# Moving a finished attention output by transfers instead of transposes, with the division after it

## What was changed

For all units but the last, the turn to tokens, the division there and the turn back are replaced. The four rows of sums move to 128 partitions of 16 columns each (`dcol`), VectorE inverts them there, they are stored to DRAM and spread over the 64 partitions of the group (`oden`); the output rows move by four transfers to their places in `oT`; GpSimd multiplies `oT` by `oden`, once for two groups. The loads of the query stack are split over units g=1 and g=2, and the key loads into pairs, with the new transfers between. The last unit is still turned, divided and turned back, one half of the channels only.

```diff
+            def move_attn(u):
+                vb, g = u // G, u % G
+                sp.wait_ge(s_osb, u + 1)
+                for j in range(4):
+                    sp.dma_start(dcol[32 * j:32 * (j + 1), :],
+                                 osb[32 * j + HD:32 * j + HD + 1, :].rearrange("a (n q) -> a n q", q=16)).then_inc(s_dcol, 16)
+                if g == 0 and vb > 0:
+                    sp.wait_ge(s_pj, 2 * vb)
+                p0 = g % 2 * 64
+                for j in range(4):
+                    sp.dma_start(oT[p0 + HD * j:p0 + HD * (j + 1), g // 2, :], osb[32 * j:32 * j + HD, :]).then_inc(s_omove, 16)
+
+            def store_sums(u):
+                sp.wait_ge(s_dinv, u + 1)
+                if u > 0:
+                    sp.wait_ge(s_omove, 80 * u + 64)
+                sp.dma_start(d_scr.rearrange("j (n q) -> (j n) q", q=16), dcol[:, :]).then_inc(s_dst, 16)
+
+            def spread_sums(u):
+                g = u % G
+                sp.wait_ge(s_dst, 16 * (u + 1))
+                if g % 2 == 0 and u > 0:
+                    sp.wait_ge(s_on, u // 2)
+                p0 = g % 2 * 64
+                sp.dma_start(oden[p0:p0 + 64, :], d_scr.unsqueeze(1).broadcast_to([4, HD, 512])).then_inc(s_omove, 16)
...
             for u in range(NU):
                 vb, g = u // G, u % G
-                if g == 2 and vb + 1 < NB:
-                    stack_q(vb + 1)
+                loads = g == 2 and vb + 1 < NB
+                keys = u - 1 - FIRST_SWAP if FIRST_SWAP < u - 1 < FIRST_SWAP + G else None
+                if u > 0:
+                    move_attn(u - 1)
+                if keys is not None:
+                    stack_k(1, keys, 2, 4)
+                if loads:
+                    stack_q(vb + 1, 2, 3)
+                if u > 0:
+                    store_sums(u - 1)
+                if loads:
+                    stack_q(vb + 1, 3, 4)
+                if u > 0:
+                    spread_sums(u - 1)
+                if loads:
+                    stack_q(vb + 1, 4, 6)
+                if keys is not None:
+                    stack_k(1, keys, 4, 6)
...
                 if u + 1 < NU:
                     move_rows(u + 1)
+                if g == 1 and vb + 1 < NB:
+                    stack_q(vb + 1, 0, 2)
...
 # GpSimd, at the head of the units with g = 0 or 2
+            def divide(u):
+                pool.wait_ge(s_omove, 80 * (u + 1))
+                c = u % G // 2
+                pool.tensor_tensor(oT[:, c, :], oT[:, c, :], oden[:, :], ALU.mult).then_inc(s_on, 1)
...
 # TensorE
             def project_out(vb, i):
                 take_misc()
+                pe.wait_ge(s_on, 2 * vb)
...
-                    if kt == 1 and u > 0:
-                        turn_attn()
                     if g == 0 and vb > 0:
-                        if kt in (4, 5):
-                            turn_back(kt - 4)
...
 # ScalarE
-                    if g == 0 and vb > 0 and kt in (5, 6):
-                        copy_attn_T(kt - 5)
...
 # VectorE
-            def copy_attn():
+            def copy_attn(u):
                 dve.wait_ge(s_pv, pv_seen.next(KT))
+                if u > 0:
+                    dve.wait_ge(s_dcol, 64 * u)
+                    dve.wait_ge(s_omove, 80 * u)
                 dve.tensor_copy(osb[:, :], ps[:, PVB, :]).then_inc(s_osb, 1)
-            def divide(g):
-                dve.wait_ge(s_oTmm, oTmm.next())
-                turned = ps[:, MISC, :].rearrange("p (t j d) -> p t j d", t=4, j=4)
-                link(dve.reciprocal(rden[:, :, :], turned[:, :, :, HD]))
-                dve.tensor_tensor(otok[...], turned[:, :, :, 0:HD], rden[...], ALU.mult).then_inc(s_on, 1)
+            def invert(u):
+                dve.wait_ge(s_dcol, 64 * (u + 1))
+                dve.reciprocal(dcol[:, :], dcol[:, :]).then_inc(s_dinv, 1)
...
                             if kt == 2 and u > 0:
-                                divide((g - 1) % G)
+                                invert(u - 1)
```

More of the change, by code:

```diff
@@ L130, in build_two_layers @@
     assert H * M <= 2 * P * P
+    d_scr = nc.dram_tensor("inverse_sums_scratch", [4, 512], F32, kind="Internal").ap()
     xn_scr = nc.dram_tensor("normed_tokens_scratch", [N, C], F32, kind="Internal").ap()
@@ L173, in build_two_layers @@
         browT = osb[0:NBC, 2 * P:3 * P]
-        otok = sb("attn_tokens", [P, 4, C])
+        oden = sb("inverse_sums_spread", [P, 512])
+        dcol = sb("sums_in_columns", [P, 16])
+        otok = rest[:, :, :].rearrange("p c (t q) -> p (c t) q", t=2)
         oT = sb("attn_normed_T", [P, NC, 512])
-        rden = sb("denominators", [P, 4, 4])
         mpart = sb("max_of_chunks", [P, 2, 16, 4])
@@ L300, in build_two_layers @@
         s_osb = sem("attn_T_copied")
-        s_oTmm = sem("attn_transposed")
+        s_dcol = sem("sums_turned_to_columns")
+        s_dinv = sem("sums_inverted")
+        s_dst = sem("inverse_sums_stored")
+        s_omove = sem("attn_rows_moved")
         s_on = sem("attn_divided")
-        s_o2 = sem("attn_transposed_back")
-        s_oT = sem("attn_normed_T_copied")
+        s_oTmm = sem("last_attn_transposed")
+        s_otok = sem("last_attn_divided")
+        s_o2 = sem("last_attn_transposed_back")
+        s_oT = sem("last_attn_copied")
         s_pj = sem("attn_projected")
@@ L384, in store_k, with stack_k @@
                              kparts[:, c, :, :]).then_inc(s_kst[c], 16)
-            def stack_k(layer, g):
-                for b, part in enumerate(KPART):
+            def stack_k(layer, g, b0=0, b1=6):
+                for b in range(b0, b1):
+                    part = KPART[b]
                     if layer == 1 and b in (2, 4):
@@ L409, in store_q, with stack_q @@
                 sp.wait_ge(s_jst, jst.next(48))
-            def stack_q(vb, apart=True):
+            def stack_q(vb, r0, r1, apart=True):
                 b = vb % QB
                 q0 = (vb & 1) * (H * 512)
-                for r, part in enumerate(QPART):
+                for r in range(r0, r1):
+                    part = QPART[r]
                     if apart and r > 0:
@@ L443, in _ @@
             store_q(0)
-            stack_q(0, apart=False)
+            stack_q(0, 0, 6, apart=False)
             sp.wait_ge(s_ones, 32)
@@ L477, in swap_k @@
                 sp.wait_ge(s_sc, 4 * KT * u)
-                stack_k(1, old)
+                stack_k(1, old, 0, 2)
             FIRST_SWAP = G * (QB - 1) + 1
@@ L483, in _ @@
                 vb, g = u // G, u % G
-                if g == 2 and vb + 1 < NB:
-                    stack_q(vb + 1)
+                loads = g == 2 and vb + 1 < NB
[16 more added lines that the diff above has]
+                    stack_k(1, keys, 4, 6)
                 if u == FIRST_SWAP:
                     swap_k(u, 0)
+                    stack_k(1, 0, 2, 6)
                 if g == 1 and vb == 4:
@@ L639, in _ @@
                     add_expert_bias(vb - 2)
+                if g % 2 == 0 and u > 0:
+                    divide(u - 1)
+                if u == NU - 1:
+                    pool.wait_ge(s_omove, 80 * u)
+                    pool.tensor_tensor(oT[0:64, 1, :], oT[0:64, 1, :], oden[0:64, :], ALU.mult).then_inc(s_on, 1)
                 if g == 1 and vb + 1 < NB:
@@ L731, in value_tile @@
                 ins.then_inc(s_vmm, 1)
-            norm_seen, jt_seen, xa_seen, oTc_seen, xT_seen, v_seen, lg_seen, kept_seen, y_seen = (Count() for _ in range(9))
+            jt_seen, xa_seen, xT_seen, v_seen, lg_seen, kept_seen, y_seen = (Count() for _ in range(7))
             v_seen.next(KT)
@@ L1039, in _ @@
                 weigh(NU - 1, KT - 1, half)
-            turn_attn()
-            turn_back(0)
-            turn_back(1)
+            take_misc()
+            pe.wait_ge(s_osb, NU)
+            for t in range(4):
+                ins = pe.transpose(ps[:, MISC, t * P:(t + 1) * P], osb[:, t * P:(t + 1) * P], ident[:, :])
+            ins.then_inc(s_oTmm, 1)
+            pe.wait_ge(s_otok, 1)
+            for t in range(4):
+                ins = pe.transpose(ps[:, SCB, t * P:(t + 1) * P], otok[:, t, P:2 * P], ident[:, :])
+            ins.then_inc(s_o2, 1)
+            pe.wait_ge(s_oT, 1)
             project_out(NB, 0)
@@ L1212, in probabilities @@
                 act.activation(probs[0:r, par, j, :], ps[0:r, SCB + bank_of(4 * kt + j)[0], :], ACT.Exp, scale=SCALE).then_inc(s_exp, 1)
[L1214 to L1218, removed]
             def unit(u):
@@ L1286, in _ @@
                 unit(u)
-            copy_attn_T(0)
-            copy_attn_T(1)
+            act.wait_ge(s_o2, 1)
+            act.activation(oT[64:P, 1, :], ps[64:P, SCB, :], ACT.Copy).then_inc(s_oT, 1)
             act.wait_ge(s_sg, QB - 1)
@@ L1422, in _ @@
             pv_seen = Count()
-            oTmm = Count()
-            def copy_attn():
+            def copy_attn(u):
                 dve.wait_ge(s_pv, pv_seen.next(KT))
+                if u > 0:
+                    dve.wait_ge(s_dcol, 64 * u)
```

(25 more changed lines are left out.)

## What the kernel has to compute

```python
def xattn(x, cond, ...):
    q = (x @ q_w + q_b).reshape(B, N, H, hd).transpose(0, 2, 1, 3)
    k, v = ...                                   # of the 1601 context rows
    attn = softmax(einsum('bhnd,bhmd->bhnm', q * scale, k), axis=-1)
    out = einsum('bhnm,bhmd->bhnd', attn, v)
    out = out.transpose(0, 2, 1, 3).reshape(B, N, C)
    return out @ proj_w + proj_b

x = x + xattn0(layernorm(x), ctx); x = x + moe0(layernorm(x))
x = x + xattn1(layernorm(x), ctx); x = x + moe1(layernorm(x))
```

## The kernel as it stood

| | before |
|---|---|
| time, median of 3 | 1729.76 us |
| profiled execution: its time, its span | 1731.54 us, 1729.8 us |
| busy: PE, DVE, ACT, POOL | 1588.0, 1245.4, 1045.9, 330.3 us |
| chain that ended last | PE 76%, DVE 14%, issue 3%, ACT 2%, DMA 2% |
| costliest on PE | L844 746.3, L872 652.1, L893 519.0 us |
| costliest on DVE | L1414, 2048 reductions, 1042.5 us |

### Its profile

The page is one execution under the profiler, slowest core; times in us unless marked ns, Lnnn a source line. Parts: engine busy times, 40 slices in busy tenths (PEclk is TensorE's granted clock), DMA queues, the critical chain, the costliest instruction groups (busy, mean ns, idle before and its releaser), DMA issues.

```text
span 1729.8 us, 56146 instructions
## 1 busy us (share of the span) xinstructions
PE 1588.0 (92%) x24740; PEld 873.7 (51%) x24740; DVE 1245.4 (72%) x2768; ACT 1045.9 (60%) x1936; POOL 330.3 (19%) x625
## 2 busy tenths in 40 slices
PE   5699999999999999999999999999999951899997
PEld 3336445555545554555455455545555421567665
DVE  3288888888888888988889899898989318222211
ACT  3127777776777777777777687777877830222221
POOL 5002000220222013112201220031001010243432
PEclk8659999999999999999999999999999975799999
DMA  6940110020002002222210020012000021153531
GB/s 131 142 84 3 45 33 21 3 52 9 21 3 64 3 5 49 49 37 36 54 22 3 14 53 20 3 33 51 3 15 15 2 100 47 28 142 78 139 81 22
DMA packets 58924, 74.13 MB, mean 43 GB/s; under 512 B 8554, under 2 KB 51441, under 8 KB 58546
## 3 DMA queue, kind: packets, MB, share of 16 engines
q1 hardware_dynamic: 52536, 62.15, 15.5%
q0 software_dynamic: 6144, 8.39, 2.7%
HBM read 50.47 MB, written 19.66 MB: 41 GB/s over the span
## 4 chain that ended last, share of the span: by engine, by line
PE 76%; DVE 14%; issue 3%; ACT 2%; DMA 2%; POOL 1%; SPq 1%; DVEq 0%; POOLq 0%
PE ps L844 17%; PE ps L872 17%; PE ps L893 17%; DVE max_of_chunks L1414 11%; PE ps L1108 7%; PE ps L1127 6%; PE ps L709 6%; ACT probs_or_context L1212 2%; DMA query_stack<-max_rows 1%; PE ps L729 1%; PE ps L750 1%; PE ps L911 1%; SPq L427 1%; PE ps L918 1%; DVE ln_stats L1338 1%
## 5 line engine op out<-in xcount | busy, mean ns | idle before, releaser
L1414 DVE TENSOR_REDUCE max_of_chunks<-ps 128x1 f32<-128x401 f32 x2048 | 1042.5, 568 | 172.4 <-PE ps L844 162.8
L1212 ACT ACTIVATE probs_or_context<-ps 128x512 f32<-128x512 f32 (+1 forms) x1664 | 923.5, 597 | 315.9 <-PE ps L872 306.5
L844 PE MATMUL ps<-key_stack,query_stack 96*32 96x401 bf16 x8192 | 746.3, 343 | 29.9 <-DVE max_of_chunks L1414 15.7
L872 PE MATMUL ps<-query_stack,key_stack 99*32 99x512 bf16 x6528 | 652.1, 382 | 10.5 <-DMA query_stack<-max_rows 5.5
L893 PE MATMUL ps<-probs_or_context,values_and_ones 128*32 128x256 f32 x6656 | 519.0, 380 | 3.3 <-ACT probs_or_context L1212 3.0
L844 PEld LDWEIGHTS ps<-key_stack,query_stack 96*32 96x32 bf16 x8192 | 244.3, 97 | 257.7 <-DVE max_of_chunks L1414 108.7
L872 PEld LDWEIGHTS ps<-query_stack,key_stack 99*32 99x32 bf16 x6528 | 193.5, 97 | 189.7 <-ACT probs_or_context L1212 34.8
L893 PEld LDWEIGHTS ps<-probs_or_context,values_and_ones 128*32 128x32 f32 x6656 | 202.8, 110 | 129.9 <-ACT probs_or_context L1212 51.5
L619 POOL TENSOR_TENSOR max_parts<-zero_column,max_work 128x16 bf16<-128x16 f32 x32 | 7.0, 218 | 845.7 <-DVE max_work L1420 845.7
L1108 PE MATMUL ps<-query_stack,key_stack 128*128 128x512 f32 x256 | 115.7, 607 | 0.7 <-ACT query_stack L1298 0.7
L1303 ACT ACTIVATE key_stack<-ps,bias_columns 128x512 f32<-128x512 f32 x64 | 44.0, 687 | 118.9 <-PE ps L1108 118.9
(11 more groups left out here) (167 smaller groups left out, 799.0 us busy)
## 6 DMA issues: line engine op xcount, KB each, us to landing
key_stack<-in_L_ffn_W_dram SPq DMA_DIRECT2D x16, 1024.0 KB, 8.3
query_stack<-q_parts_scratch SPq DMA_DIRECT2D x48, 256.0 KB, 4.3
key_stack<-k_parts_scratch SPq DMA_DIRECT2D x48, 200.1 KB, 5.0
q_parts_scratch<-parts SPq DMA_DIRECT2D x24, 256.0 KB, 2.9
k_parts_scratch<-key_stack SPq DMA_DIRECT2D x2, 1200.8 KB, 10.9
k_parts_scratch<-parts SPq DMA_DIRECT2D x9, 256.0 KB, 3.1
out_dram<-x_resident SPq DMA_DIRECT2D x4, 512.0 KB, 3.1
normed_tokens_scratch<-x_normed SPq DMA_DIRECT2D x4, 512.0 KB, 4.4
```

The lines of the kernel that those rows point to most:

```text
L844: ins = pe.matmul(ps[c0:c0 + COLS, bank, 0:MC], Qs[0:MAXROW, q0 + c0:q0 + c0 + COLS], ks[0:MAXROW, h, m0:m0 + MC], start=True, stop=True, ...
L872: ins = pe.matmul(ps[c0:c1, SCB + bank, :], ks[0:ROWS, h, kt * P + c0:kt * P + c1], Qs[0:ROWS, q0:q0 + 512], start=True, stop=True, tile_p ...
L1212: act.activation(probs[0:r, par, j, :], ps[0:r, SCB + bank_of(4 * kt + j)[0], :], ACT.Exp, scale=SCALE).then_inc(s_exp, 1)
L1414: dve.tensor_reduce(mpart[:, u % 2, n // 4, n % 4:n % 4 + 1], ps[:, bank_of(n)[0], 0:MC], AX.X, ALU.max).then_inc(s_mx, 1)
```

## Measured

Change in run time: -1.6%.

| | before | after |
|---|---|---|
| median | 1730.5 us (4 runs, 1727.5 to 1732.4) | 1701.8 us (4 runs, 1697.9 to 1704.8) |
| ratio, 95% interval | | 0.9838, 0.9823 to 0.9853 |
| profiled execution: time, span | 1731.54, 1729.8 us | 1697.87, 1696.1 us |

The kernel is 28.8 us faster. The profiled execution of after is the fastest of its four, so the spans differ by 33.7 us and the medians by 28.8. Of those 33.7 us, 2.3 lie ahead of the first attention output, 27.5 in the attention stage and 3.9 behind it.

What follows compares the result with a forecast made beforehand. The prediction took TensorE, busy 1188 of 1220 us, to bound the attention stage. From 1729.8 us it took 27 us of transposes, with small bank waits and inversion delays cancelling, giving 1702 us, range 1691 to 1719.

Steps and rivals of the forecast that it cites:

- Forty-six sets of four transposes at 0.59 us each take 27 us off the path: Attention stage, TensorE: removing 31 of 32 turns to tokens and 15 of 16 back shortens the stage by 27 us.
- Small waits for the shared bank are worth a few microseconds: Attention stage: waits for the shared PSUM bank go, worth a few microseconds, cancelled by about 3 us of inversion waits.
- VectorE doesn't take over as the bound: Attention stage: VectorE loses the multiply, keeps the copy and a reciprocal, and has 166 us of idle time.
- The transfers and the product on GpSimd stay off the path: Ten transfers a unit and a GpSimd multiply per two units cost nothing; product needed only at next block's step 6.
- The inversion fits its 5.5 us, but for about 3 us of waits beside the query loads: Step 2, VectorE: four sum transfers take 4 to 4.5 us; 0.5 us waits possible in seven units with query loads.
- The path to "slower": Step 2: single-row transfers take 4.3 us after 2.4 us of issue, costing 37 us, giving 1740 us; slower's chance 0.09.

## Review

### Why the prediction was right in time and direction, and where it was not

The forecast was 1702 us, from 27 us less on TensorE; 1701.8 us was measured. That the two agree within 1 us is luck: the number is closer than its steps, of which some were too small and others too large.

The main cause of the outcome is that TensorE no longer turns each unit's output to tokens and back. With 45 sets of four constant transposes put back at the old places the kernel took 1721.0 us, 19.2 us of the gain; with readers on VectorE and ScalarE beside them, which hold the shared PSUM bank as before, it took 1727.8 us, 26.0 of 28.8 us. So a smaller part, up to 6.8 us, goes with the readers and the bank.

**Forty-six sets of four transposes at 0.59 us each take 27 us off the path.** The mechanism holds, the size is less certain. A set put back holds TensorE's order for 0.58 us and costs 0.43 us by the medians (19.2 / 45), 0.56 us by one trace each (25.2 / 45). The traces show little made good elsewhere: 25.2 of the sets' 26.1 us are there, and TensorE waited 13.9 us for VectorE's reductions with the sets and without them (its weight loads 67.6 and 75.8 us). What sets the two figures apart stays open; the runs with the sets put back spread over 10 us. And the last of the 46 sets lies behind the stage, in the tail.

**Small waits for the shared bank are worth a few microseconds.** Right in kind and size as far as waits go: before, TensorE waited 3.8 us, in 6 waits, for VectorE's read of the bank, and with the readers put back 3.1 us, in 7. The readers cost 6.8 us by the medians, and the rest of that isn't traced to a wait. The prediction set these waits off against delays of the inversion, so they are not in its sum.

**VectorE doesn't take over as the bound.** Confirmed. One more product of 0.361 us a unit, 11.2 us in all, made 1702.2 us of 1701.8 us, less than the runs of either kernel differ among themselves.

**The transfers and the product on GpSimd stay off the path.** This step missed, in one unit of 31. In unit 16, while the second layer's keys are loaded, the store of the inverses waited 4.2 us behind a pair of 200 KB loads, the product started 4.1 us later behind the output's copy than without the pair, and TensorE stood 3.8 us before the projection. With that pair moved behind the spread the kernel took 1695.9 us, so the step cost 5.9 us. The prediction looked at the query loads in flight and never at the key loads, though the change puts a pair of them right ahead of the store. The Trainium skill, "DMA: Bandwidth & Descriptors", section "Queues, rings and completion order", says that each DMA engine consumes the descriptors of a ring in order; with that the trace agrees: 4.2 us for the small store behind key loads, 1.4 us without them.

**The inversion fits its 5.5 us, but for about 3 us of waits beside the query loads.** Issue took 2.45 us against 2.4 forecast, landing 2.2 us against 1.8. VectorE waited for the sums five times, 6.1 us in all, against 3 us forecast; 4.1 of them are one wait in the last unit. With the sums' moves, inversion, store, spread and product all left out the kernel took 1692.4 us, 3.5 us under the run without the key wait. The path to "slower", every inversion 1.2 us late, did not occur.

**What the prediction left out.** The last unit is turned back by half. From the last copy to the end of its second residual add the kernel before took 14.3 us and the one after 10.4 us, in one trace each. 1.7 us of that are the set and the copy that went. The rest is the clock. In both, TensorE had been busy for only part of the 8 us ahead (4.2 before, 4.9 after), and the granted clock fell, to 0.66 and 0.62 over the second 4 of them. In the next 4 us it stayed down before and came back after (the clock is the third number from the end):

```profile
1402.00:1406.00 4.00, 3.15 (x32) 1.12 (x24) 0.69 (x1) 2.24 (x2) 0.00 (x0) 0.50 0.00 0
```

```profile
1372.00:1376.00 4.00, 3.03 (x48) 1.26 (x40) 0.70 (x2) 0.75 (x1) 0.00 (x0) 0.95 0.02 6
```

The projection's halves took 3.64 and 3.64 us before, 3.09 and 1.93 us after. In other runs with the same tail as after it all took 10.4 to 13.0 us, so this part is scatter more than gain.

The terms don't close. The gain of 28.8 us plus the costs of the new path (9.4 us) is 38 us of removal; 26 us are shown by putting back, the tail gives up to 4 us, and some 8 us stay open. About 3 of them may come of adding up what doesn't add: in the run with turns and readers the key loads made unit 16 only some 3.0 us longer (43.99 against 41.02 us before), and not 5.8; there TensorE waited 2.9 us and the granted clock stayed at 1.00. The others may lie in the split query loads, which no run undid, or in scatter: the two runs with turns put back spread over 8 to 10 us.

### What to carry to other kernels

Where one engine is busy for 97% of a stage, small work taken out of its order counts at about its own time or less, here 0.43 to 0.56 us for a set of 0.58 us. The engines that read its results, and the waits for the PSUM bank between them, can add to that: 6.8 us to 19.2 us here, of which some 3 us are waits in the trace. Work moved to transfers is off the path only as long as nothing large is ahead of it in the queue: go through every unit in which other loads are issued, not the typical one. Ask of a small transfer in a dependent chain what was issued just before it.

### What the runs showed of the hardware

- A stall of TensorE of 3.8 us cost 5.8 us in its unit. Before it the granted clock was 1.00; in the 15 us behind it, it was 0.89, although TensorE was busy for 14.8 of them, and 32 matmuls took 3.01 us instead of 1.93 us. The Trainium skill, "TensorE: Matmul & The Clock Gate", section "What's actually happening", gives the clock two levels only, 1.2 and 2.4 GHz; read so, 0.89 is a mean over time at both, and the tail before, at 0.50 from 1402 to 1406 us, is time at the lower one.
- A wait of TensorE of 3.0 us was followed by 15 us at a granted clock of 0.89, and one of 2.9 us at the same place in another run by 15 us at 1.00. The unit with the first took 45.82 us, the one with the second 43.99 us.
- An 8 KB store landed in 1.4 us with little ahead of it and in 4.2 us behind two loads of 200 KB from the same issuing engine (4.5 and 4.0 us in two other units).
- VectorE took 11.2 us more of work in a stage in which it is busy for 87%, and the median rose by 0.4 us, four runs each.
